# A four-layer kernel whose KAN stage keeps columns-first y instead of its SiLU in DRAM, with new orders on every engine

## The diff under test

Before, ScalarE computed the SiLU of the columns-first copy of y in place (`turned`), the result went to DRAM, and 8 transfers brought it into `ku[:, 1]`, where TensorE reads it. Now `turned` itself goes to DRAM, the 8 transfers bring it into `ku[:, 1]`, and ScalarE computes the SiLU there, in place. TensorE's K2 product with the SiLU waits for that (`silu_k2`), and `turn_y` now also waits until K2's input has been read out of `turned`. All tables of positions are new; `STAGES` falls from 7 to 4. ScalarE's three SiLUs stand at these positions (modulo 256 in brackets):

| step | before | after |
|---|---|---|
| SiLU for K2 | 950 (182) | 777 (9) |
| SiLU of PN's output | 711 (199) | 529 (17) |
| SiLU for K4 | 1255 (231) | 1052 (28) |

```diff
-RATIO = {K1: 965, K2: 1029, K3: 1162, K4: 1330}
+RATIO = {K1: 768, K2: 866, K3: 979, K4: 1177}
-EXP = {K1: (959, 1013), K2: (1027, 1047), K3: (1127, 1187), K4: (1317, 1366)}
+EXP = {K1: (765, 798), K2: (812, 893), K3: (978, 1002), K4: (1170, 1206)}
...
-SILU = {PN: 711, K4: 1255}
-TURN_Y, SILU_TURNED, BETA, MEASURE = 353, 950, 697, 1125
-LOAD_X, LOAD_R, STORE = 723, 1625, 1858
-FEED_Y, FEED_U, BACK = {K1: 1101, K2: 1139}, {K1: 1273, K2: 1361}, {K1: 1434, K2: 1478}
-KEEP_U = {K1: 1096, K2: 1268}
+SILU = {PN: 529, K4: 1052}
+TURN_Y, SILU_K2, BETA, MEASURE = 194, 777, 493, 913
+LOAD_X, LOAD_R, STORE = 84, 935, 1114
+FEED_Y, FEED_U, BACK = {K1: 351, K2: 432}, {K1: 601, K2: 525}, {K1: 709, K2: 753}
+KEEP_U = {K1: 352, K2: 440}
...
-STAGES = 7
+STAGES = 4
...
             def keep_u(kind, t):
-                sp.wait_ge(u_ready[PN] if kind == K1 else copied_u, t + 1)
-                sp.dma_start(kept_u[kind][t // 2, t % 2], U[:, t % 2] if kind == K1 else turned[:]).then_inc(u_kept[kind], 16)
+                sp.wait_ge(u_ready[PN] if kind == K1 else copied_y, t + 1)
+                sp.dma_start(kept[kind][t // 2, t % 2], U[:, t % 2] if kind == K1 else turned[:]).then_inc(u_kept[kind], 16)
...
-            def silu_turned(t):
-                act.wait_ge(copied_y, t + 1)
-                act.wait_ge(kin_loaded[K2], 128 * t + 128)
+            def silu_of_k2(t):
+                act.wait_ge(ku_loaded[K2], 128 * t + 128)
                 tables(SILU_SET)
-                a.activation(turned[:], turned[:], ACT.Silu).then_inc(copied_u, 1)
+                a.activation(ku[:, 1], ku[:, 1], ACT.Silu).then_inc(silu_k2, 1)
...
             def turn_y(t):
                 dve.wait_ge(normed, t + 1)
                 wait_past(dve, u_kept[K2], 16 * t)
+                wait_past(dve, kin_loaded[K2], 128 * t)
                 v.tensor_copy(columns_first(turned[:]), rows_first(Y[:, t % 2])).then_inc(copied_y, 1)
...
             def others(kind, t):
-                if kind in (K1, K2):
+                if kind == K1:
                     pe.wait_ge(ku_loaded[kind], 128 * t + 128)
+                elif kind == K2:
+                    pe.wait_ge(silu_k2, t + 1)
```

More of the change, by code:

```diff
@@ L1609 @@
 UNITS = 256
[L1610 to L1618, removed]
@@ L1619 @@
-RATIO = {K1: 965, K2: 1029, K3: 1162, K4: 1330}
-ANCHOR = {K1: (952, 975), K2: (1017, 1044), K3: (1111, 1167), K4: (1313, 1356)}
-EXP = {K1: (959, 1013), K2: (1027, 1047), K3: (1127, 1187), K4: (1317, 1366)}
[L1622 to L1629, removed]
@@ L1630 @@
-SILU = {PN: 711, K4: 1255}
-TURN_Y, SILU_TURNED, BETA, MEASURE = 353, 950, 697, 1125
-LOAD_X, LOAD_R, STORE = 723, 1625, 1858
-FEED_Y, FEED_U, BACK = {K1: 1101, K2: 1139}, {K1: 1273, K2: 1361}, {K1: 1434, K2: 1478}
-KEEP_U = {K1: 1096, K2: 1268}
+CENTER = {PN: 60, K1: 442, K2: 492, K3: 431, K4: 879}
+MOVE = {PN: 269, K1: 640, K2: 702, K3: 634, K4: 1062}
+SQUARE = {PN: 335, K1: 652, K2: 712, K3: 663, K4: 1063}
+VARIANCE = {PN: 167, K1: 459, K2: 532, K3: 475, K4: 917}
+LOG = {PN: 362, K1: 674, K2: 730, K3: 688, K4: 1065}
@@ new lines @@
+ROOT = {PN: 433, K1: 693, K2: 748, K3: 741, K4: 1067}
+SPREAD = {PN: 281, K1: 524, K2: 589, K3: 564, K4: 921}
+SCALE = {PN: 51, K1: 279, K2: 395, K3: 340, K4: 676}
+EVACUATE = {K1: 877, K2: 939, K3: 643, K4: 1248}
+RATIO = {K1: 768, K2: 866, K3: 979, K4: 1177}
+ANCHOR = {K1: (755, 795), K2: (808, 869), K3: (964, 980), K4: (1159, 1202)}
+EXP = {K1: (765, 798), K2: (812, 893), K3: (978, 1002), K4: (1170, 1206)}
+GROW = {K1: {1: 369, 2: 370, 3: 400, 5: 410, 6: 411, 7: 413},
+        K2: {1: 470, 2: 483, 3: 484, 5: 485, 6: 486, 7: 487},
+        K3: {1: 539, 2: 541, 3: 552, 5: 564, 6: 568, 7: 572},
+        K4: {1: 748, 2: 749, 3: 753, 5: 762, 6: 766, 7: 778}}
@@ L1635 @@
+PRODUCT = {K1: (603, 619, 622, 639, 657, 667, 668, 670),
+           K2: (688, 692, 699, 700, 706, 716, 719, 726),
+           K3: (801, 803, 805, 807, 822, 829, 834, 839),
+           K4: (994, 1005, 1010, 1023, 1037, 1038, 1039, 1040)}
+SILU = {PN: 529, K4: 1052}
[3 more added lines that the diff above has]
+KEEP_U = {K1: 352, K2: 440}
 MOVED_BY_ACT = (PN, K1, K2, K3, K4)
@@ L1690, in window_layer @@
         args, exps, ratios, grown = (sem_of(n, KANS) for n in ("args", "exps", "ratios", "grown"))
-        normed, used, copied_y, copied_u, measured, x_loaded, r_loaded, stored = (
-            sem(n) for n in ("normed", "used", "copied_y", "copied_u", "measured", "x_loaded", "r_loaded", "stored"))
+        normed, used, copied_y, silu_k2, measured, x_loaded, r_loaded, stored = (
+            sem(n) for n in ("normed", "used", "copied_y", "silu_k2", "measured", "x_loaded", "r_loaded", "stored"))
         u_ready = sem_of("u_ready", (PN, K4))
@@ L1695, in window_layer @@
         kin_loaded, ku_loaded, back_loaded, u_kept = (sem_of(n, (K1, K2)) for n in ("kin_loaded", "ku_loaded", "back_loaded", "u_kept"))
-        kept_u = {kind: net.scratch(f"kept_silu{kind}") for kind in (K1, K2)}
+        kept = {kind: net.scratch(f"kept_in{kind}") for kind in (K1, K2)}
         block = local.enter_context(nc.Block())
@@ L1802, in feed_u @@
                 wait_past(sp, back_loaded[kind], 128 * t)
-                pieces = kept_u[kind][t // 2, t % 2].rearrange("(r e a q) (z n) -> e a r q z n", r=GROUP, e=2, a=GROUP, z=BAND)
+                pieces = kept[kind][t // 2, t % 2].rearrange("(r e a q) (z n) -> e a r q z n", r=GROUP, e=2, a=GROUP, z=BAND)
                 for a in range(GROUP):
@@ L1928, in round_ @@
                             silu(kind, t)
-                    if (t := now.due(u, SILU_TURNED)) is not None:
-                        silu_turned(t)
+                    if (t := now.due(u, SILU_K2)) is not None:
+                        silu_of_k2(t)
                     if (t := now.due(u, BETA)) is not None:
```

## The program it belongs to

```python
def _fastkan(x, ln_g, ln_b, ws, wb, bb):
    ln = _layernorm(x, ln_g, ln_b)
    basis = jnp.exp(-((ln[..., None] - GRID) / DENOM) ** 2)        # 8 bases
    return basis.reshape(*basis.shape[:-2], -1) @ ws.T + silu(x) @ wb.T + bb
y = _layernorm(wins, pn_g, pn_b)                                   # PN
a = _fastkan(y by columns, k1...)                                  # K1
d = _fastkan(y by rows, k2...)                                     # K2
e = _fastkan(y by channels, k3...)                                 # K3
z = _fastkan(a + d + e, k4...)                                     # K4
out = z + wins
```

## Where the time went without the edit

| | us |
|---|---|
| median of 3 runs | 10559.77 (10529.98 to 10573.42) |
| the profiled execution's own time | 10551.36 |
| its span | 10549.5 |
| TensorE busy in the span | 8578.3 (81%) |
| VectorE busy | 8409.6 (80%) |
| ScalarE busy | 7794.1 (74%) |
| ScalarE table loads | 334.9, 261 times, from 4419.5 to 9753.7 |

### One profiled run, no edit

How to read it: one execution, slowest core, us unless ns; L and a number is a source line. 1 busy time by engine, 2 the same in 40 slices (tenths; PEclk the granted TensorE clock), 3 DMA queues, 4 the chain that set the end, 5 groups by cost and what they waited for, 6 DMA issues and landing times. The chain is left out here.

```text
span 10549.5 us, 356857 instructions
## 1 busy us (share of the span) xinstructions
PE 8578.3 (81%) x161448; PEld 4558.7 (43%) x161448; DVE 8409.6 (80%) x7666; ACT 7794.1 (74%) x5968; POOL 0.2 (0%) x4
## 2 busy tenths in 40 slices
PE   0898979997665789688888888888888888888788
PEld 0344423333443568444444444444444444444344
DVE  6677756666777678588988888888888888888887
ACT  0555545554653455399999999999999999997798
POOL 0000000000000000000000000000000000000000
PEclk9999989998887999799999999999999999998899
DMA  7899979996765468566666666666666666665576
GB/s 294 240 260 255 252 196 264 264 262 201 276 271 216 123 210 277 161 144 145 139 144 146 142 145 137 143 149 141 142 139 137 150 142 144 140 138 117 180 212 195
DMA packets 1202699, 1960.06 MB, mean 186 GB/s; under 512 B 125088, under 2 KB 946208, under 8 KB 1114528
## 3 DMA queue, kind: packets, MB, share of 16 engines
q1 hardware_dynamic: 1201184, 1937.23, 69.9%
HBM read 852.00 MB, written 545.26 MB: 132 GB/s over the span
## 5 line engine op out<-in xcount | busy, mean ns | idle before, releaser
L2007 DVE SCALAR_TENSOR_TENSOR ex<-ratio,ex 128x2048 f32<-128x2048 f32 x1536 | 3512.9, 2291 | 501.1 <-ACT ratio L1917 276.0
L2132 PE MATMUL out<-ex,kan_basis 32*32 32x512 f32 x65536 | 2667.0, 630 | 123.8 <-ACT x_to_x L1922 47.2
L2132 PEld LDWEIGHTS out<-ex,kan_basis 32*32 32x32 f32 x65536 | 1168.9, 106 | 1138.1 <-issue 709.5
L556 PE MATMUL conv<-uc,w 128*32 128x512 f32 x12288 | 1449.3, 598 | 21.8 <-DMA uc<-u 21.8
L463 ACT ACTIVATE v<-conv,cb 128x512 f32<-128x512 f32 x512 | 351.2, 686 | 911.6 <-PE conv L556 419.4
L1909 ACT ACTIVATE ex<-ex 128x2048 f32<-128x2048 f32 x512 | 974.7, 1904 | 2.3
L556 PEld LDWEIGHTS conv<-uc,w 128*32 128x32 f32 x12288 | 488.0, 109 | 736.9 <-issue 679.9
L2265 DVE TENSOR_TENSOR d<-xt 128x2313 f32<-128x2313 f32 (+2 forms) x256 | 621.7, 2494 | 91.0 <-PE acc L2319 90.7
L2319 PE MATMUL acc<-d,weights 32*32 32x512 f32 x16384 | 626.5, 599 | 79.5 <-issue 72.5
L2079 PE MATMUL norm<-sq,c_kan_ones 128*32 128x128 f32 x10240 | 396.1, 300 | 289.7 <-ACT sq L1862 213.1
L2089 PE MATMUL norm<-roots,c_sel 32*128 32x128 f32 x10240 | 442.1, 317 | 187.8 <-ACT roots L1898 74.2
(11 more groups left out here) (276 smaller groups left out, 14208.3 us busy)
## 6 DMA issues: line engine op xcount, KB each, us to landing
uc<-u SPq DMA_DIRECT2D x2048, 129.0 KB, 3.5
xt<-in_x SPq DMA_DIRECT2D x128, 1024.0 KB, 7.2
t<-v SPq DMA_DIRECT2D x128, 1024.0 KB, 7.0
ku<-kept_silu SPq DMA_DIRECT2D x1024, 128.0 KB
back_k<-ku SPq DMA_DIRECT2D x1024, 128.0 KB
xt<-in_x SPq DMA_DIRECT2D x32, 2048.0 KB, 7.7
xt<-t SPq DMA_DIRECT2D x64, 1024.0 KB, 6.9
tt<-t SPq DMA_DIRECT2D x64, 1024.0 KB, 11.9
```

The lines of the kernel that those rows point to most:

```text
L556: last = m.matmul(conv[QUAD * b:QUAD * b + QUAD, k % 2, :], w_sb[:, o, d, :], uc[:, h, b, 2 * p:2 * p + 2, d:d + COLS], start=(d == 0), st ...
L2007: v.scalar_tensor_tensor(base_buffer(kind, n, t), ratio[:], LARGEST, base_buffer(kind, n - 1, t), ALU.min, ALU.mult).then_inc(grown[kind], 1)
L2132: last = m.matmul(out[rows(i), g, :], k["kan_basis"][rows(g), kind - 1, n, :], base[rows(g), cols(i)], start=(n == 0), stop=(n == BASES - ...
```

## Measured

Change in run time: -1.1%.

The kernel after the change takes 10419.97 us (median of 4 runs, 10417.65 to 10444.66), the kernel before 10556.28 us (median of 4). The ratio is 0.9888, with a 95% interval from 0.9871 to 0.9904: 1.1% faster, about 118 us by the ratio.

What follows compares the result with a forecast made beforehand. ScalarE, the fullest engine in the window stage, was taken as the bound: two table loads fewer a tile save 164 us, cut to some 140 us, giving 10420 us, 8 times in 10 between 10300 and 10530 us.

Steps and rivals of the forecast that it cites:

- Two loads a tile fall away, 2.57 us, 164 us in all: Window stage: grouping the three SiLUs leaves two of four table loads, saving ScalarE 2.57 us a tile, 164 us over 64.
- ScalarE is the fullest engine, so time taken off it comes off the tile: Window stage: ScalarE, busy 76.5 us of each 82.5 us tile, falls to 73.9 us; with idle time unchanged, all 164 us arrives.
- The idle time stays, and a little is lost; 140 us: ScalarE's 6.0 us idle a tile stays; a little off the 164 us for VectorE and new orders leaves some 140 us.
- VectorE is nearly as full and may hold it: Window stage: VectorE's 72.5 us a tile comes close to ScalarE's new 73.9 us, a reason to take a little off.
- A late load of K2's buffer is the way to the other side: Late transfer before K2's SiLU stops ScalarE: 5.8 us each tile costs 371 us, giving 10767 us; slower by over 0.5%: 0.11.

Runs made afterwards that it cites:

- new code, three positions fitted: Code of the change in the orders of before, except K2's SiLU, its input's keeping and both SiLU-input loads (K1 1223, K2 1265): 10583.09 us, ratio 1.0041.
- pair elsewhere: Kernel after the change with one more pair of table loads a tile, ahead of K3's second square: 10447.85 us, ratio 0.9925.

## Review

### Why the prediction of the time was right, and which of its steps was not

**Main cause.** The kernel became 1.1% faster (ratio 0.9888, 10420 us) because two table loads fewer met new orders in which the loads stand in the loop that sets the tile; fewer loads alone gave nothing. After the change a tile is set by a loop: VectorE's products from K4's ratio to K1's ratio (32.3 us), then ScalarE from K1's ratio over the SiLUs to K4's next ratio (48.4 us). Both remaining loads lie in ScalarE's stretch, so one more pair there costs about its whole length: with it the kernel took 10571.07 us, 173 us more by the ratios (151 us by the medians), 2.4 to 2.7 us a tile for 2.57 us of loads. VectorE's stretch counts in the same way: when a copy on GpSimd lengthened it by 3.6 us, the tile grew by 3.0 us. In the old orders fewer loads gain nothing; in the new orders it depends on where the loads stand (ratios to the kernel before):

| | four loads a tile | two loads | none |
|---|---|---|---|
| old orders | 1 | 1.0041 (new code, three positions fitted) | 1.0028 |
| new orders | 1.0052 (pair at the SiLUs), 0.9925 (pair elsewhere) | 0.9888 | 0.9873 |

I take the pair at the SiLUs as the stand-in for SiLUs that are not grouped, since each SiLU that stands apart brings its loads to its own place, and that place is in the loop here; this is an argument, no run has ungrouped SiLUs in the new orders. With the pair beside the loop the new orders keep two thirds of the gain, so how much of the 1.1% is theirs can't be told as one number.

**"Two loads a tile fall away, 2.57 us, 164 us in all."** Right in count and length: the loads fell from 144 to 74 in 3000 us of steady tiles, at 1283 ns each. The Trainium skill, "ScalarE: Activation LUTs", section "What ACT_TABLE_LOAD costs", gives the same 1283 ns and adds a drain, for about 2.66 us a switch. This trace shows no such drain: the load starts 0.02 us after the operation before it ends and the next follows 0.01 us after the load. The pair put into the loop delayed the next SiLU by 2.71 us: two loads of 1.28 us and 0.14 us more, of which 0.10 us is the overlap of two operations in a row that a load takes away. The same page's rule to group functions by table set ("Rules for kernel authors") paid here only in the orders whose loop ran over the loads.

**"ScalarE is the fullest engine, so time taken off it comes off the tile."** This is the step that doesn't hold as a rule. In the old orders, all four loads taken away made nothing faster: 10566.83 us, ratio 1.0028, and ScalarE's idle time grew from 216.9 to 379.7 us in 3000 us. In the new orders, a pair of loads put beside the loop, where ScalarE had waited 1.67 us for TensorE, cost 39 us instead of 173 us, although ScalarE was then busy 95% of the stage. Taking away the last two loads gave some 16 us by the ratios, 40 us by the tile time of the traces, because ScalarE then waited for TensorE. A pair of loads has been worth 173, 39, 16 to 40 us and nothing, by where it stood and what stood next to it.

**"The idle time stays, and a little is lost; 140 us."** Right in size: the gain is 118 us by the ratio, 136 us by the medians. The tile fell by 1.88 us where the loads give 2.57 us, and ScalarE's idle time in 3000 us rose from 216.9 to 249.2 us, 0.7 us a tile. But the sum assumed that idle time is a constant beside the work, and the runs show that it isn't: in the old orders it took in all that was saved. Both kernels have nearly the same idle time by different waits, which the sum by busy time could not know. That the median came out at 10420 us to the microsecond is luck, and the size of the gain owes as much to this coincidence as to the reasoning.

**"VectorE is nearly as full and may hold it."** Half right. It isn't a limit by itself: with four of its products a tile halved, 4.6 us less of it, the kernel took 10399.02 us (ratio 0.9881, against 0.9888); with the loads gone too, 10379.99 us. But it is half of the loop. The halved products shortened its stretch by 1.4 us, and ScalarE's grew by 0.9 us in waits for TensorE, so the gain was gone before it reached the tile.

**"A late load of K2's buffer is the way to the other side."** It didn't happen in the new orders: ScalarE waited 0.4 us in 3000 us ahead of that SiLU. But the danger was real, one engine further on. The issuing queue works in order, and with sixteen issues of 21.6 us in a row, placed so in the old orders, not K2's buffer came late but K1's input or x, whichever stood behind: 11067 and 11065 us, 5% slower. The kernels before and after both issue these loads eight at a time (mostly 7 to 12 us), so this is a price that both avoid, and no part of the gain.

**The rival that the clock made the gain.** The granted clock rose from 0.94 to 0.97 in the stage, both near the upper level of 2.4 GHz. With the pair of loads back at the SiLUs it was 0.95, above the kernel before, and that kernel was slower than before; so was the new code in the old orders, at 0.95. The clock alone doesn't order the times; whether it gave a part of the gain isn't shown.

**Open.** Which loop of waits sets the tile in the old orders is not shown by an experiment; seen are PN's SiLU waiting for the buffer that TensorE reads for K3 (31.3 us in 3000 us once the loads were gone, 0.4 us before), the transfer of K1's input (32.5 us), and the variances (44.5 us). Nor is it shown which chain holds the new orders near 79.3 us without loads. TensorE shortened by 4.9 us a tile gave 1.0 us, and then its centering waited 89.7 us in 3000 us for the transfer of x.

### What to carry to other kernels

Where three engines are 85 to 93% busy and wait for each other, the busiest one isn't the limit by that alone: follow the waits back over one tile until the chain closes, and price a change only if it stands in that loop. To test it on the chip, put the same extra work once into the loop and once beside it. Extra work tells more than cuts here: a cut in the loop meets the next chain at once and seems to show that the engine doesn't matter. A saving and the orders that put it on the path should be timed together before either is dropped. Count the issue time of a queue that works in order, too: eight small transfers held it for 5 to 13 us here, and what stands behind them is late.

### What the runs showed of the hardware

VectorE's two-input products stand still while GpSimd copies. A copy of 128x2048 fp32 takes 3923 ns on GpSimd, 2058 ns on VectorE. The product that met it took 5.9 us instead of 2.29 us; it began some 0.1 us after the copy and ended 2.1 us after it, so it did nearly all of its work once the copy was done. The Trainium skill, "GPSIMD Engine Reference", section "1. Specifications", says that GpSimd shares its SBUF interfaces with VectorE, with contention where VectorE's instruction has two SBUF inputs; the products do, and the trace agrees. VectorE's scalings, which read one input from SBUF and one from PSUM, never met a copy in the 3000 us, so nothing is shown for them.

A table load costs ScalarE its 1283 ns and some 0.13 us more: 0.02 us before it, 0.01 us behind it, and the 0.10 us by which two of its operations otherwise overlap.

The time that one issue holds the queue is no fixed figure. For the same load of 128 KB into the SiLU buffers single issues took 507 to 2634 ns before and 507 to 3979 ns after, with medians of 1241 and 620 ns, but nearly the same mean, 1095 and 1057 ns.
